# Cross attention's 257th key: its value added by ScalarE and GpSimd, three banks of a tile's last chunk copied by ScalarE, and other orders at the stage's beginning and end

**Profiler page.** How to read it: one execution, slowest core, us unless ns; L and a number is a source line. 1 busy time by engine, 2 the same in 40 slices (tenths; PEclk the granted TensorE clock), 3 DMA queues, 4 the chain that set the end, 5 groups by cost and what they waited for, 6 DMA issues and landing times.

```text
span 1520.9 us, 23259 instructions
## 1 busy us (share of the span) xinstructions
PE 1494.1 (98%) x8012; PEld 1208.3 (79%) x8012; DVE 786.9 (52%) x1245; ACT 539.9 (35%) x1089; POOL 859.4 (57%) x701
## 2 busy tenths in 40 slices
PE   7999999999999999999999999999999999999998
PEld 5666788888888888778888888888888888888886
DVE  5776336154162396846436436436436446446346
ACT  3335323132132243333433433433333433433342
POOL 1111221211302221588798798798798798797795
PEclk9999999999999999999999999999999999999999
DMA  9772310100101000021121121121121121121122
GB/s 366 282 291 113 134 56 29 56 28 28 55 28 55 29 1 22 8 77 49 41 76 44 46 76 36 53 75 35 56 71 34 54 76 34 55 76 34 55 62 110
DMA packets 41798, 110.38 MB, mean 73 GB/s; under 512 B 4672, under 2 KB 4800, under 8 KB 39328
## 3 DMA queue, kind: packets, MB, share of 16 engines
q1 hardware_dynamic: 41328, 109.07, 21.0%
q10 hardware_dynamic: 432, 0.79, 0.2%
HBM read 105.65 MB, written 4.19 MB: 72 GB/s over the span
## 4 chain that ended last, share of the span: by engine, by line
PE 91%; DVE 5%; issue 1%; ACT 1%; DMA 1%; SPq 0%; DVEq 0%
PE ps L1249 37%; PE ps L1269 18%; PE ps L900 9%; PE ps L901 8%; PE ps L902 8%; PE ps L934 3%; PE ps L976 2%; PE ps L952 2%; PE ps L906 1%; DVE t_raw L1598 1%; PE ps L1050 1%; PE ps L1093 1%; DMA ctx<-in_ctx 1%; DVE x L1681 1%; DVE x L1584 1%
## 5 line engine op out<-in xcount | busy, mean ns | idle before, releaser
L536 POOL TENSOR_TENSOR b_lo<-blk,b_hi 128x512 fp32r<-128x512 f32 x180 | 239.5, 1339 | 53.2 <-ACT b_hi L795 45.0
L463 POOL TENSOR_TENSOR w_lo<-raw,w_hi 128x2048 fp32r<-128x2048 f32 x16 | 74.5, 4655 | 300.9 <-ACT w_hi L649 300.9
L1681 DVE TENSOR_TENSOR x<-ps,x 128x1024 f32<-128x1024 f32 x210 | 242.1, 1208 | 0.0
L1249 PE MATMUL ps<-xT_hi,b_hi 128*128 128x512 f32 x480 | 187.0, 390 | 2.2 <-DVE x L1584 2.2
L1249 PE MATMUL ps<-xT_hi,b_lo 128*128 128x512 f32 x480 | 186.8, 389 | 0.0
L1249 PE MATMUL ps<-xT_lo,b_hi 128*128 128x512 f32 x480 | 186.8, 389 | 0.0
L1269 PE MATMUL ps<-b_hi,b_hi 128*128 128x512 f32 x420 | 166.4, 396 | 0.0
L1269 PE MATMUL ps<-b_lo,b_hi 128*128 128x512 f32 x420 | 163.8, 390 | 0.0
L1269 PE MATMUL ps<-b_hi,b_lo 128*128 128x512 f32 x420 | 163.7, 390 | 0.0
L1655 DVE TENSOR_TENSOR hid<-ps,kept 128x512 f32<-128x512 f32 x60 | 41.5, 691 | 229.6 <-PE ps L1249 189.7
L536 POOL TENSOR_TENSOR b_lo<-s_sum,b_hi 128x512 fp32r<-128x512 f32 x105 | 138.4, 1318 | 30.5 <-ACT b_hi L795 30.5
(11 more groups left out here) (166 smaller groups left out, 3232.1 us busy)
## 6 DMA issues: line engine op xcount, KB each, us to landing
blk<-in_blocks SPq DMA_DIRECT2D x180, 256.0 KB, 2.7
ctx<-in_ctx SPq DMA_DIRECT2D x64, 512.0 KB, 8.7
raw<-in_w SPq DMA_DIRECT2D x19, 1024.0 KB, 4.9
x<-in_x SPq DMA_DIRECT2D x8, 512.0 KB, 4.8
out<-x SPq DMA_DIRECT2D x16, 256.0 KB, 2.6
xn<-in_ext ACTq DMA_DIRECT2D x3, 128.0 KB, 6.6
mask<-in_mask ACTq DMA_DIRECT2D x1, 257.0 KB, 8.4
extT<-in_ext_t ACTq DMA_DIRECT2D x1, 128.0 KB, 3.8
```

What stands on the lines that cost most here:

```text
L463: pool.tensor_tensor(w_lo[wslot][:, :], raw[slot][:, :], w_hi[wslot][:, :].bitcast(F32), ALU.subtract).then_inc(split_done[slot], 1)
L536: pool.tensor_tensor(b_lo[slot][:, :], src[:, :], b_hi[slot][:, :].bitcast(F32), ALU.subtract).then_inc(block_lo, 1)
L1249: mm = pe.matmul(ps[:, bank, :], stat[a], moving[b], start=first and m == 0, stop=(s == 3 and m == 2), skip_group_check=True)
L1681: dve.tensor_tensor(part, ps[:, bank:bank + 2, :], part, ALU.add).then_inc(down_added, 1)
```

**Old kernel.**

| | us |
|---|---|
| median of 3 runs | 1522.84 (1522.38 to 1523.93) |
| the profiled execution | 1522.65 |
| its span, first to last instruction | 1520.9 |
| TensorE busy | 1494.1 (98% of the span) |
| VectorE, ScalarE, GpSimd busy | 786.9, 539.9, 859.4 |
| TensorE waits or runs slow in the cross attention | 0 to about 34 and about 148 to 160 |
| first projection matmul (L900) | 165.33 |

**Task.**

```python
def _L0_xattn_ref(hidden_states, memory_tokens, memory_mask):
    scale = 1.0 / jnp.sqrt(D)
    scores = jnp.einsum('bsd,bmd->bsm', hidden_states, memory_tokens) * scale
    scores = jnp.where(memory_mask[:, None, :], scores, -1e30)
    attn = softmax(scores, axis=-1)
    readout = jnp.einsum('bsm,bmd->bsd', attn, memory_tokens)
    return jnp.where(valid_b[:, None, None], readout, 0)
...
x = x + _L0_xattn_ref(_layernorm(x), ctx_2048, mask_BxS2_bk0)
x = x + _L0_attn_ref(_layernorm(x), Wq, Wk, Wv, Wo)        # 16 heads, causal, 32 tokens
x = x + _L0_ffn_ref(_layernorm(x), w_gate, w_up, w_down)   # 4096 hidden
```

**Modification.** The extra key's value no longer goes through TensorE. The host now lays out its rows once per token, so `ext_in[t]` is a 128x1024 tile (512 KB). SyncE loads it to one of two buffers `ext_row`. VectorE's `sums` ends in a 128x1 product `prob_ext`, the extra probability times `inv_valid`. ScalarE's `weigh_extra` multiplies the tile by it in place, and GpSimd's `add_extra` adds it to x in two halves; `add_readout` on VectorE now waits for that. ScalarE copies three banks of chunk 3, VectorE one. `valid` is computed tile by tile. At the end ScalarE normalises all eight row tiles, the orders on all engines differ, the last readout uses banks 0 and 1, `raw[0]` is loaded before the last tile's context, and its split starts inside the loop.

```diff
         def by_act(c):
-            return 3 if c % KP < 2 else 2
+            return 2 if c % KP == 2 else 3
...
-        ROW_BANKS = (6, 6, 0, 2, 6, 0, 2, 2)
+        ROW_BANKS = (6, 6, 0, 2, 6, 2, 6, 2)
+        LAST_READOUT = 0
+
+        def row_buffer(t):
+            return xn[0 if t and t % 2 == 0 else 1]
...
+            def extra_rows(t):
+                sync.dma_start(ext_row[t % 2][:, :], ext_in[t]).then_inc(ext_full[t % 2], 16)
...
+            extra_rows(0)
             for t in range(1, RING):
                 tile(t)
+            extra_rows(1)
             for t in range(RING, NT):
+                if t == NT - 1:
+                    sync.dma_start(raw[0][:, :], w_in[0]).then_inc(raw_full[0], 16)
                 sync.wait_ge(readout_done, t - RING + 1)
                 tile(t)
-            sync.dma_start(raw[0][:, :], w_in[0]).then_inc(raw_full[0], 16)
+                sync.wait_ge(ext_added, t - RING + 1)
+                extra_rows(t - 1)
+            sync.wait_ge(ext_added, NT - 2)
+            extra_rows(NT - 1)
...
+            def add_extra(t):
+                pool.wait_ge(ext_weighted, t + 1)
+                for half in range(2):
+                    cols = slice(half * HALF, (half + 1) * HALF)
+                    ins = pool.tensor_tensor(x[:, t, cols], x[:, t, cols], ext_row[t % 2][:, cols], ALU.add)
+                ins.then_inc(ext_added, 1)
...
                 if t + 1 < NT:
-                    for j in range(3):
+                    for j in range(2):
                         ext_columns(t + 1, j)
+                    add_extra(t)
+                    ext_columns(t + 1, 2)
                 if t + 2 < NT:
                     next_scale(t + 2)
-                if t + 1 < NT:
+                if t + 2 < NT:
                     scales(1, t)
                     ext_columns(t + 1, 3)
+                elif t + 1 < NT:
+                    first_queries(range(0, 2))
+                    ext_columns(t + 1, 3)
+                    scales(1, t)
                 else:
...
+                    first_queries(range(2, 4))
+                    add_extra(t)
                     scales(1, t)
...
                 act.activation(flat(pT[:, :, :]), ps[:, PT, 0:MB], ACT.Copy)
-                act.activation(p_ext[:, :], ps[0:3 * B, PT, MB:MB + P], ACT.Copy).then_inc(pt_hi_done, 1)
...
+            def weigh_extra(t):
+                act.wait_ge(inv_ready, t + 1)
+                act.wait_ge(ext_full[t % 2], (t // 2 + 1) * 16)
+                row = ext_row[t % 2]
+                act.activation(row[:, :], row[:, :], ACT.Copy, scale=prob_ext[:, 0:1]).then_inc(ext_weighted, 1)
...
                 probabilities(t)
+                weigh_extra(t)
                 context(t + 1, 2)
                 if t == 5:
                     row_normalise(0)
                 if t == 6:
                     row_normalise(1)
+                    row_normalise(2)
+                    pair_split(0, 0)
                 context(t + 1, 3)
...
-                pe.wait_ge(spread, t + 1)
-                pe.transpose(ps[0:3 * B, PT, MB:MB + P], flat(prob_ext[:, :, :]), ident[:, :]).then_inc(pt_psum, 1)
...
-                    mm = pe.matmul(ps[:, RO + h, :], p_ext[:, :], ext[:, h * HALF:(h + 1) * HALF],
-                                   start=False, stop=True, skip_group_check=True)
...
-            turn_rows(6)
-            pe.wait_ge(xt_ready, 6)
+            pe.wait_ge(xt_ready, 4)
+            pe.wait_ge(readout_free, NT)
             job(Q_BANKS[0], 0, 0).then_inc(q_done, 1)
...
+                dve.tensor_tensor(prob_ext[:, :], prob[:, MB:M], inv_valid[:, :], ALU.mult)\
+                    .then_inc(inv_ready, 1)
-            def probabilities(t):
-                dve.wait_ge(pt_hi_done, t + 1)
...
             def add_readout(t):
                 dve.wait_ge(readout_done, t + 1)
-                noted_wait()
+                dve.wait_ge(inv_ready, t + 1)
+                dve.wait_ge(ext_added, t + 1)
...
                 add_readout(t)
                 row_stats(t)
+                context(t + 1, 3)
                 fills(t + 1)
-                context(t + 1, 3)
```

More of the change, by code:

```diff
@@ L89, in build @@
         pT = sb(a, "pT", [P, MT, P])
-        p_ext = sb(a, "p_ext", [3 * B, P], F32R)
-        ext = sb(a, "ext", [3 * B, D], F32R)
+        ext_row = [sb(a, f"ext_row{i}", [P, D]) for i in range(2)]
         extT = sb(a, "extT", [P, KD, B])
         mask = sb(a, "mask", [P, NT, M], U8)
-        whose = sb(a, "whose", [P, 2 * B - BT])
         valid = sb(a, "valid", [P, NT, 1])
@@ L163, in build @@
         first_full = [[sem(f"first_full{h}_{b}") for b in range(BT)] for h in range(2)]
-        whose_done = sem("whose_done")
         ext_column = sem("ext_column")
-        spread = sem("spread")
+        inv_ready = sem("inv_ready")
+        ext_weighted = sem("ext_weighted")
+        ext_added = sem("ext_added")
         mask_full = sem("mask_full")
-        ext_full = sem("ext_full")
+        ext_full = [sem(f"ext_full{i}") for i in range(2)]
         ext_t_full = sem("ext_t_full")
@@ L473, in ext_columns, with first_queries @@
                     .then_inc(ext_column, 1)
-            pool.wait_ge(const_done, 4 + BT)
[L477 to L481, removed]
+            def first_queries(parts):
+                pool.wait_ge(hi_done, 1)
+                for part in parts:
+                    cols = slice(part * HALF, (part + 1) * HALF)
+                    ins = pool.tensor_tensor(w_lo[0][:, cols], raw[0][:, cols],
+                                             w_hi[0][:, cols].bitcast(F32), ALU.subtract)
+                    if part == 3:
+                        ins.then_inc(split_done[0], 1)
+            def add_extra(t):
[4 more added lines that the diff above has]
+                ins.then_inc(ext_added, 1)
+            pool.wait_ge(const_done, 4 + BT)
             next_scale(0)
@@ L654, in _ @@
             context(0, 0)
-            for i in range(3):
-                act.dma_start(xn[1][i * B:(i + 1) * B, :], ext_in).then_inc(ext_full, 16)
             act.dma_start(mask[:, :, :], mask_in).then_inc(mask_full, 16)
@@ L679, in _ @@
                     row_hi(1)
-            pair_split(0, 0)
             row_normalise(3)
             row_hi(2)
+            row_normalise(4)
             exps(NT - 1)
             row_hi(3)
+            probabilities(NT - 1)
+            weigh_extra(NT - 1)
+            row_hi(4)
             row_normalise(5)
-            row_hi(4)
-            probabilities(NT - 1)
+            row_normalise(6)
             row_hi(5)
@@ L1401, in _ @@
                 next_turned(t + 1)
-                if t == 0:
-                    noted(dve.tensor_reduce(valid[:, :, 0], mask[:, :, :], AX.X, ALU.max))
-                    noted_wait()
                 context(t + 1, 0)
-                if t == 0:
-                    dve.wait_ge(ext_hi_done, 1)
-                    low = slice(2 * B, 3 * B)
-                    dve.tensor_tensor(ext[low, :], xn[1][low, :], ext[low, :].bitcast(F32), ALU.subtract)\
-                        .then_inc(ext_done, 1)
                 sums(t)
                 context(t + 1, 1)
-                probabilities(t)
                 context(t + 1, 2)
```

109 lines of the change are left out of this document (37 added, 72 removed).

**Outcome.** The kernel now needs 1.0% less time.

The changed kernel takes **1507.28 us** (median of 4 runs, 1507.24 to 1507.43), where the kernel before took 1522.84 (4 runs, 1522.38 to 1523.93): a ratio of 0.9897, 95% interval 0.9883 to 0.9912. It is 15.6 us faster, and the time stands 0.3 above the forecast 1507.0, which lies 15.8 under the median before. The sum came out right, in part by luck: the beginning's term holds a transfer that was sized too low, and the loop's term holds two errors of opposite sign.

The account below looks back on a forecast made before the run. The prediction took TensorE to bound the kernel, with 91% of the chain of waits. Beginning 3.6, loop 5.7 and end 6.4 sum to 15.7 us off 1522.65: 1506.95, say 1507.0, range 1504.5 to 1511.5.

Parts of the forecast that it names:

- The bound: TensorE is 91% of the chain of waits; its rows stand end to end through a 17.0 us tile, no wait.
- The beginning: Stage start to tile 1's third context chunk: transfers bind instead of instructions; chunk starts at 30.2, gaining 3.6 us.
- The mis-sized term: Beginning: removing the three `ext` transfers from ScalarE's queue is worth 1.3 us, between 1.0 and 1.7.
- The loop: Cross-attention loop, tile 1's third chunk to the last tile: six readouts and five transposes less on TensorE, 5.7 us gained.
- Removed work: Each loop tile: two L978 of 0.43 and one transpose of 0.11 leave TensorE, 0.97 us.
- No waits: Each loop tile: the other engines keep up with TensorE's 16.0 us, with 0.2 us to spare.
- The end: Last tile's start to the first projection matmul: 25.7 us instead of 32.1, gaining 6.4 us.
- the collision that was weighed: Last tile: GpSimd's second split pair of `raw[0]` meets VectorE's mask addition; fully, the end comes 0.65 us later.
- Additions and weighing: Each tile: GpSimd's additions take 1.29 us each and ScalarE's `weigh_extra` 1.25, hidden, the new wait costing nothing.
- The clock: Rival, end stretch: TensorE's clock falls during readout and turns, price 1 to 2 us, 1508.5; chance 27%.
- The rival path ScalarE, GpSimd, VectorE: Loop tile bound by this path through longer additions or handing over, 1.5 to 4 us, 1509 to 1511; chance 12%.
- The list of signs: Wrong if: L974 waits for VectorE's chunk-3 copy, L1369 for GpSimd, additions over 1.4, clock under 1 from 140 to 150.

Follow-up runs that it names:

- kernel 3: The kernel before, without the extra key's matmuls and transposes, and without ScalarE's copy and VectorE's low part of its probability: 1513.9 us.
- kernel 5: The changed kernel with the three 32x1024 `ext` transfers put back on ScalarE's queue ahead of the mask, their data unused: 1509.39 us.
- kernel 1: The changed kernel with GpSimd copying the extra key's column of chunk 3 ahead of the row scale: 1504.24 us.
- kernel 2: On top of kernel 1, ScalarE copies two banks of chunk 3 again and VectorE two: 1506.01 us.
- kernel 7: The changed kernel with rows 5 normalised and turned ahead of the last readout, as in the old order: 1509.61 us.
- kernels 4 and 10: The changed kernel without extra row loads, weighing and additions (4): 1507.31 us; with rows loaded but neither weighed nor added (10): 1508.68 us.
- kernel 9: The changed kernel with one unused 128x768 transfer (0.39 MB) put ahead of the mask on ScalarE's queue: 1508.44 us.

**Why the prediction was right, point by point.**

**The bound.** "TensorE rows end to end", so a change counts only where TensorE waits: right. Kernel 3 shows both halves of it: 8.7 us for the removed work, and 1.6 us withheld by waits for VectorE. One reading under it was wrong: the tile before did hold a wait, a hidden one (see the loop).

**The beginning: 3.6, measured 4.1.** The mechanism was the one named, transfers in place of instructions, within the range given (2.9 to 4.2). The mis-sized term is what the three `ext` transfers cost, 1.3 in the sum, 2.1 to 2.3 by kernel 5. The prediction saw that this queue's bytes "went slower than the others" and had 1.7 as an upper end; it counted the time that their packets took and not what they did to the rate of the whole stretch (320 GB/s in the kernel before, 331 in kernel 5, 408 without them). The larger size alone would have moved the chunk by 0.8 to 1.0, and it came only 0.5 earlier than forecast; the difference is within the 0.5 by which this place scatters.

**The loop: 5.7, measured 4.8.** Two errors.
- *Removed work*, "0.43 + 0.43 + 0.11 = 0.97 us a tile", was 1.4: with no waits a tile takes 15.6 (kernel 1), not 16.0. Each of the two L978 had cost the records around it 0.13 (kernel 3), 0.26. And the last chunk's scores take 1.91 in kernel 1 where they took 2.07 before, 0.16. The traces give its reason: before, VectorE's second copy of chunk 3 ended 0.07 ahead of the weight load of the scores' second half, as in kernel 2, which has the two copies back and loses 0.34. The prediction read the tile before as having "no wait"; this one was too short for the view to print, and the third bank on ScalarE removed it.
- *No waits*, "the loop runs at TensorE's rate with 0.2 us to spare", was wrong. The step that failed is "Queued behind on GpSimd are a column copy (0.2) and the next tile's scale": it stops there, and the list goes on with the row's scale and chunk 3's column copy. By the prediction's own numbers, VectorE's statistics end at 12.95. GpSimd's scale, two shifts and the copy took 1.23 together in the kernel before (94.39 to 95.62) and 1.38 in the changed one (87.46 to 88.84), so they end at 14.2 to 14.4 us of the tile, 0.3 to 0.5 behind the 13.9 at which TensorE wants the second half of the scores. The wait was there to be read. It was 0.45, and cost 0.63 a tile.

The first error gives back 0.4 a tile and the second takes 0.63, so the tile came out at 16.22. That this is close to 16.0 is luck: the tile is set by a wait for GpSimd and not, as forecast, by TensorE.

**The end: 6.4, measured 6.7.** 25.4 us for 25.7, the last readout 19.86 after the last tile's start for 20.05, and the projection right behind the turns. Of the collision that was weighed nothing is seen: the addition of the mask took 0.44, and GpSimd's split pair had ended at 141.08, before it began at 141.46. The reason given for the gain, rows 5 and 6 behind the readout, is shown by kernel 7 for rows 5, at 1.8 us of it; the rest was not taken apart.

**Additions and weighing.** 1.29 and 1.25 were taken, 1.28 and 1.20 measured, hidden as said (kernels 4 and 10). One step does not follow from its own numbers: pT from 3.9, its 0.43 and then 1.25 end at 5.6 and not at 5.4. The weighing ended 1.48 behind the start of pT (78.74 to 80.22), at some 5.4, so the slip did no harm.

**The rivals.** The clock did not fall from 140 to 150, and not in kernel 7 either, where TensorE stood for 1.8 us. In the kernel before it had fallen at the end of the stage, after a stop of 2.33. The rival path ScalarE, GpSimd, VectorE is half right: VectorE and GpSimd bind the tile, but at the last step, by the order of a list and not by the length of an addition (kernels 4 and 10 have none and the same tile). The price is 3.0 us, part of which the larger gain on TensorE hid. No addition was slow; the longest took 1.29.

**What would have shown it.** The list of signs held waits of L974 for VectorE's copy and of L1369 for GpSimd, not of L974 for GpSimd. Only the two general signs caught it: the tile of 16.22 against 16.0, and TensorE's rows no longer end to end.

**What to carry to other kernels.**

When a loop gets shorter, follow every engine's list to its end of the tile, not only past the new instructions: what does not depend on the tile's work (here a copy of 0.35 us) must stand ahead of what waits for it, and moving it one line was worth 3.0 us. Cost a removed matmul by the stretch with it and without it, its neighbours included, and cost a transfer by the rate of the whole stretch in which it ran. A chain that shows one engine end to end can still hold a short wait; compare the same records elsewhere. A forecast that meets the time can be wrong in two places, so hold each stretch against its own number before trusting the reasons.

**What was not expected of the hardware.**

- Three transfers of 32 partitions x 1024 f32 (0.39 MB) on a second queue cost the others 2.1 to 2.3 us (kernel 5); one of 128 x 768 on the same queue 1.1 to 1.2 (kernel 9).
- A 96x128 by 96x512 matmul amid 32-row ones cost the records around it 0.13 us beside its own 0.43 (kernel 3).
- A wait that the view prints as 0.45 us between two halves of 16 score matmuls cost 0.63, start to start (kernel 1).
- TensorE's issue gaps in an untouched loop grew from 3.4 to 4.8 us in 15 rounds in the two kernels without the weighing and the additions (4 and 10), and in none of the others (3.4 or 3.5), kernel 3 with its own shortened lists among them. The cause stays open. It is as large as many an edit, so a kernel with work taken out can read slower than the one with it.
